# Half of the experts' constant rows summed on VectorE instead of TensorE, and batch 0's attention products moved up

### What is the reference?

```python
def attn(x, g, uv_w, gamma, beta, w_rel, o_w, res_scale):      # x: layernorm of the input, 8 x 512 x 128
    B, L, D = x.shape
    norm = jnp.linalg.norm(x, axis=-1, keepdims=True) * D ** (-0.5)
    xn = x / jnp.maximum(norm, EPS) * g
    uv = jax.nn.silu(xn @ uv_w.T)
    u = uv[..., :E]
    v = uv[..., E:2 * E]
    base = uv[..., 2 * E:]
    base = base[:, :, None, :] * gamma[None, None] + beta
    base = _rope_seq(base)
    q = base[:, :, 0]
    k = base[:, :, 1]
    qk = jnp.einsum('bis,bjs->bij', q, k)
    idx = jnp.arange(L)[None, :] - jnp.arange(L)[:, None] + (L - 1)
    qk = qk + w_rel[idx][None]
    kernel = jnp.square(jax.nn.relu(qk / sqrt_s))
    out = u * jnp.einsum('bij,bje->bie', kernel, v)
    out = out @ o_w.T
    return x * res_scale + out

def ffn(x, gamma, beta, Wr, br, W1, b1, W2, b2):                # 8 experts, H = 128, F = 512, top 2
    residual = x
    xn = (x - mu) * jax.lax.rsqrt(var + LN_EPS) * gamma + beta
    probs = jax.nn.softmax(xn @ Wr + br, axis=-1)
    scores, idx = jax.lax.top_k(probs, K)
    ...
        return jax.nn.relu(xn @ W1_e + b1_e) @ W2_e + b2_e
    ...
    c = jnp.einsum('ef,efh->eh', jax.nn.relu(b1), W2) + b2
    c_total = c.sum(axis=0)
    sel_full = jnp.take_along_axis(full, idx[..., None], axis=2)
    c_sel = c[idx]
    output = jnp.sum(scores[..., None] * (sel_full - c_sel + c_total), axis=2)
    return residual + output

x = x + attn(_layernorm(x), ...)
x = x + ffn(x, ...)
```

### What does the change do?

Experts 0 to 3 keep their products on TensorE, closed by the product with `b2`. For experts 4 to 7 VectorE forms `sums`: in `sums[:, 0]` the sum over the four experts and their four chunks of W2 times max(b1, 0), and in one further plane for each expert the same with min(b1, 0), eight operations of 128 x 128 for each expert. Experts 4 and 5 are summed in the prologue, 6 in the pass of batch 1 and 7 in the pass of batch 2, each of the latter two between `xT_rest` and `gate`. In the pass of batch 2 five TensorE products (`constant_sums`) reduce the planes over the partitions, ahead of `output(2)`; VectorE adds the result to `c_rows` one pass later, and the store and load of `c_rows` follow behind the row copies of batches 2 and 3. In the prologue `attend(0)` is moved up between batch 1's transposes and projections, `output(0)` ahead of batch 2's base projection, `gate(0)` ahead of `xT_rest(2)`, and ScalarE's last square of batch 0 ahead of the evacuation of batch 1's transposes.

```diff
--- before.py
+++ after.py
@@ -124,6 +124,7 @@
         b1_max = sb("b1_max", [P, NE * T])
         b2_rows = sb("b2_rows", [NE, D])
         c_rows = sb("c_rows", [NE, D])
+        sums = sb("sums", [P, 1 + NE // 2, D])
         d_b1 = W1s[:, :, F:]
@@ -242,6 +243,7 @@
         s_pool0 = sem("pool_constants")
         s_wT_ps, s_wT = sem("weights_transposed_psum"), sem("weights_transposed")
         s_b1_ps, s_b1 = sem("b1T_ps"), sem("b1T_step")
+        s_sum = sem("expert_sums")
         s_c_ps, s_c_rows, s_c_out, s_d = sem("c_rows_ps"), sem("c_rows_ready"), sem("c_rows_stored"), sem("d_loaded")
         first_var, first_rstd = sem("first_mean_var"), sem("first_mean_rstd")
@@ -369,11 +371,6 @@
             sp.dma_start(y2[(BATCH - 1) * L * TOPK:, :].rearrange("(a p) d -> p a d", p=P),
                          zrow[:, 0:D].unsqueeze(1).broadcast_to([P, T * TOPK, D])).then_inc(y2_zeroed, 16)
-            sp.wait_ge(s_c_rows, 1)
-            sp.dma_start(c_long, c_rows[:, :]).then_inc(s_c_out, 16)
-            sp.wait_ge(s_c_out, 16)
-            sp.dma_start(d_b1[:, :, 0:D], c_long.partition_broadcast(P)).then_inc(s_d, 16)
-
             def copy_rows(b):
                 sp.wait_ge(xs2_ready, b + 1)
                 after(sp, scattered[b % 2], 16 * TOPK * T * (b // 2))
@@ -381,6 +378,12 @@
             for b in range(BATCH - 2):
                 copy_rows(b)
+                if b == 2:
+                    sp.wait_ge(s_c_rows, 2)
+                    sp.dma_start(c_long, c_rows[:, :]).then_inc(s_c_out, 16)
+                if b == 3:
+                    sp.wait_ge(s_c_out, 16)
+                    sp.dma_start(d_b1[:, :, 0:D], c_long.partition_broadcast(P)).then_inc(s_d, 16)
             def load_block(n):
                 k = n % NSLOT
@@ -705,8 +708,8 @@
             squares(0, 1)
             squares(0, 2)
             scaled_x(1)
+            squares(0, 3)
             evac_xT(1, 1)
-            squares(0, 3)
             silu(1, 0, 1)
             silu(1, 1, 1)
             scaled_x(2)
@@ -803,10 +806,19 @@
                         i = e * T + c
                         nc.tensor.matmul(B_m[0:NE, P:2 * P], b1_cols[:, i, :], W2s[:, i * D:(i + 1) * D],
                                          start=(i == 0), stop=False)
-                if NE - 1 in experts:
+                if NE // 2 - 1 in experts:
                     te.wait_ge(s_ld_b2, 16)
                     nc.tensor.matmul(B_m[0:NE, P:2 * P], ones[0:NE, 0:NE], b2_rows[:, :],
                                      start=False, stop=True).then_inc(s_c_ps, 1)
+
+            def constant_sums():
+                te.wait_ge(s_sum, NE * T)
+                te.wait_ge(pos_step, POS + 1)
+                nc.tensor.matmul(B_m[0:NE, P:2 * P], ones[:, 0:NE], sums[:, 0, :], start=True, stop=False)
+                for e in range(NE // 2, NE):
+                    last = nc.tensor.matmul(B_m[0:NE, P:2 * P], eye8[:, e, :], sums[:, 1 + e - NE // 2, :],
+                                            start=False, stop=(e == NE - 1))
+                last.then_inc(s_c_ps, 1)
             def transpose_x(b):
                 after(te, silu_done, 3 * b - 2)
@@ -881,6 +893,8 @@
                 after(te, pos_step, POS * (b - 1) + 1)
                 if b == 0:
                     te.wait_ge(s_c_rows, 1)
+                if b == 2:
+                    te.wait_ge(s_c_rows, 2)
                 te.wait_ge(xs2_ready, b + 1)
                 for t in range(T):
                     last = nc.tensor.transpose(B_m[:, t * P:(t + 1) * P], rows[:, q % 2, 0, t, 0:D], ident[:, :])
@@ -957,18 +971,17 @@
             constant_rows((1,))
             project_v(0, 0)
             scores(0)
-            constant_rows((2, 3, 4))
+            attend(0, 0, (0, 1))
             transpose_x(1)
-            constant_rows((5, 6))
+            attend(0, 0, (2,))
             project_base(1, 1)
             project_u(1, 1)
-            constant_rows((7,))
-            attend(0, 0, (0, 1))
+            attend(0, 0, (3,))
             transpose_x(2)
-            attend(0, 0, (2, 3))
+            constant_rows((2, 3))
             project_v(1, 1)
+            output(0)
             project_base(2, 2)
-            output(0)
             for n, p, a, r, q in pipeline(te):
                 if a == BATCH - 2:
@@ -999,6 +1012,8 @@
                     project_base(n, q)
                 if a < BATCH - 1:
                     prefix(r)
+                    if r == 1:
+                        constant_sums()
                 else:
                     hidden(0)
                     hidden(1)
@@ -1079,6 +1094,29 @@
                 dve.wait_ge(s_wT, 3)
                 stt(G[:, 1, :], B_o[:, 0:2 * P], w_last[:, :], G[:, 0, :].bitcast(f32), ALU.subtract,
                     ALU.subtract).then_inc(s_wT, 1)
+
+            def expert_sums(e):
+
+                if e == NE // 2:
+                    dve.wait_ge(s_ld_w2, 16)
+                    dve.wait_ge(s_b1, 3)
+                for c in range(T):
+                    i = e * T + c
+                    done = 2 * (i - NE * T // 2)
+                    rows_of_w2 = W2s[:, i * D:(i + 1) * D]
+                    own = sums[:, 1 + e - NE // 2, :]
+                    if done == 0:
+                        ts(sums[:, 0, :], rows_of_w2, b1_max[:, i:i + 1], None, ALU.mult).then_inc(s_sum, 1)
+                    else:
+                        dve.wait_ge(s_sum, done - 1)
+                        stt(sums[:, 0, :], rows_of_w2, b1_max[:, i:i + 1], sums[:, 0, :],
+                                                  ALU.mult, ALU.add).then_inc(s_sum, 1)
+                    if c == 0:
+                        ts(own, rows_of_w2, b1_min[:, i:i + 1], None, ALU.mult).then_inc(s_sum, 1)
+                    else:
+                        dve.wait_ge(s_sum, done)
+                        stt(own, rows_of_w2, b1_min[:, i:i + 1], own,
+                                                  ALU.mult, ALU.add).then_inc(s_sum, 1)
             def ln1_stats(b):
                 link = chain(ln1_step, 3, b)
@@ -1442,14 +1480,16 @@
             ln1_stats(1)
             ln1_apply(1, 1)
             ln1_stats(2)
+            expert_sums(4)
             xT_rest(1, 1)
             ln1_apply(2, 2)
             rope_products(1)
             rope_sums(1)
+            gate(0, 0)
+            xT_rest(2, 2)
             dve.wait_ge(s_c_ps, 1)
             cp(c_rows[:, :], B_m[0:NE, P:2 * P]).then_inc(s_c_rows, 1)
-            xT_rest(2, 2)
-            gate(0, 0)
+            expert_sums(5)
             ln2_stats(0)
             dve.wait_ge(s_dve0, 1)
@@ -1465,6 +1505,10 @@
                 if a == BATCH - 1:
                     next(rest)
                     next(first_table)
+                if r == 2:
+                    dve.wait_ge(s_c_ps, 2)
+                    dve.wait_ge(s_c_rows, 1)
+                    tt(c_rows[:, :], c_rows[:, :], B_m[0:NE, P:2 * P], ALU.add).then_inc(s_c_rows, 1)
                 ln2_apply(r, q + 1)
                 if a == BATCH - 1:
                     last_residual(q)
@@ -1479,6 +1523,8 @@
                 tiles_before(r, top(r))
                 if n is not None:
                     xT_rest(n, q)
+                if a in (1, 2):
+                    expert_sums(5 + a)
                 gate(a, q)
                 if a == BATCH - 1:
                     hidden_relu(0)
```

### Where does the old version spend its time?

How to read it: one execution, slowest core, us unless ns; L and a number is a source line. 1 busy time by engine, 2 the same in 40 slices (tenths; PEclk the granted TensorE clock), 3 DMA queues, 4 the chain that set the end, 5 groups by cost and what they waited for, 6 DMA issues and landing times.

```text
span 313.5 us, 7669 instructions
## 1 busy us (share of the span) xinstructions
PE 304.2 (97%) x2017; PEld 244.9 (78%) x2017; DVE 241.4 (77%) x806; ACT 217.0 (69%) x439; POOL 188.1 (60%) x188
## 2 busy tenths in 40 slices
PE   7899999999999999999999999999999999999996
PEld 6656565757566575755647999989999999999996
DVE  4977569899989999888998778995555555587876
ACT  2688587585757858572553778769888888798761
POOL 5146143188787878867472787877776555455550
PEclk9999999999999999999999999999999999999999
DMA  6995431011010111102043314323443322685744
GB/s 163 264 253 180 127 120 33 0 54 43 32 53 29 60 42 43 45 17 81 20 112 78 88 51 120 97 77 112 108 109 95 87 68 71 166 238 143 238 129 134
DMA packets 40956, 31.20 MB, mean 100 GB/s; under 512 B 5660, under 2 KB 36944, under 8 KB 40916
## 3 DMA queue, kind: packets, MB, share of 16 engines
q1 hardware_dynamic: 35456, 21.88, 26.0%
q0 software_dynamic: 4192, 8.44, 8.0%
q10 hardware_dynamic: 1268, 0.40, 0.6%
HBM read 16.95 MB, written 11.88 MB: 92 GB/s over the span
## 4 chain that ended last, share of the span: by engine, by line
PE 83%; DVE 9%; ACT 3%; issue 3%; DMA 1%; POOL 0%; DVEq 0%; ACTq 0%
PE B_o L933 19%; PE B_uv L922 19%; PE B_o L867 17%; PE B_S L849 5%; PE B_o L876 4%; PE B_uv L839 3%; PE B_uv L831 3%; ACT s_rel L662 3%; PE B_m L892 2%; PE B_xT L823 2%; PE B_m L804 2%; DVE K L1391 1%; PE B_m L886 1%; PE B_xT L915 1%; PE B_S L915 1%
## 5 line engine op out<-in xcount | busy, mean ns | idle before, releaser
L568 POOL DMA_INDIRECT y<-u,xb x67 | 67.7, 1010 | 41.2 <-ACT u L695 30.6
L528 POOL DMA_INDIRECT slots<-rows,pos x64 | 68.4, 1068 | 18.1 <-issue 17.8
L933 PE MATMUL B_o<-W2s,K 128*128 x568 | 75.6, 276 | 1.5 <-DVE acc L1192 0.8
L933 PEld LDWEIGHTS B_o<-W2s,K 128*128 128x128 f32 x568 | 69.0, 192 | 2.7 <-issue 2.5
L867 PE MATMUL B_o<-K,v 128*128 128x512 f32 x128 | 60.4, 598 | 0.0
L922 PE MATMUL B_uv<-xbT,t 128*128 128x128 f32 x288 | 38.0, 275 | 0.0
L867 PEld LDWEIGHTS B_o<-K,v 128*128 128x128 f32 x128 | 22.6, 190 | 18.0 <-issue 17.4
L684 ACT ACTIVATE t<-W1s 128x644 f32 x36 | 26.5, 739 | 13.4 <-DVE yd L1397 12.0
L849 PE MATMUL B_S<-qk 128*128 128x512 f32 x64 | 34.2, 616 | 1.3 <-DVE qk L1158 0.3
L922 PEld LDWEIGHTS B_uv<-xbT,t 128*128 128x128 f32 x288 | 35.0, 192 | 0.5 <-issue 0.5
L1391 DVE TENSOR_TENSOR K<-B_uv,t 128x512 f32<-128x512 f32 x36 | 24.7, 688 | 13.4 <-PE B_uv L922 13.4
(11 more groups left out here) (239 smaller groups left out, 633.9 us busy)
## 6 DMA issues: line engine op xcount, KB each, us to landing
xb<-slots SPq DMA_DIRECT2D x71, 65.0 KB, 1.9
x_all<-L_attn_x SPq DMA_DIRECT2D x8, 256.0 KB, 2.9
W1s<-L_ffn_W SPq DMA_DIRECT2D x1, 2048.0 KB, 9.2
rows<-rows SPq DMA_DIRECT2D x8, 256.0 KB
x_all<-y SPq DMA_DIRECT2D x4, 512.0 KB, 4.6
out<-acc SPq DMA_DIRECT2D x7, 256.0 KB
y<-u,xb POOLq DMA_INDIRECT x67, 2.5
slots<-rows,pos POOLq DMA_INDIRECT x64
```

Of the source, the lines that this page charges most:

```text
L528: pool.indirect_dma_start(out=slots, out_offset=bass.IndirectOffsetOnAxis(ap=pos[:, q % 2, c:c + 1], axis=0), in_=rows[:, q % 2, c // T, c ...
L568: pool.indirect_dma_start(out=y2, out_offset=bass.IndirectOffsetOnAxis(ap=xb[:, k, D:D + 1].bitcast(u32), axis=0), in_=yb[:, k, :], in_off ...
L933: last = nc.tensor.matmul(B_y[n % 2], hT[:, n % 2, c * P:(c + 1) * P], W2s[:, bass.ds(w + c * D, D)], start=(c == 0), stop=(c == T - 1))
```

### What were the times without the change?

| | |
|---|---|
| time, median of 3 runs (lowest to highest) | 316.11 us (315.46 to 316.41) |
| the profiled execution, its time | 315.31 us |
| the profiled execution, its span | 313.5 us |
| TensorE (PE) busy | 304.2 us, 97% |
| VectorE (DVE) busy | 241.4 us, 77% |
| ScalarE (ACT) busy | 217.0 us, 69% |
| GpSimd (POOL) busy | 188.1 us, 60% |
| chain of waits that ended last, by engine | PE 83%, DVE 9%, ACT 3%, issue 3% |
| granted TensorE clock, mean | 1.00 of full |

### What was predicted before the run?

TensorE was taken to bound the kernel where the change acts. Terms -2.5 + 1.1 + 0.4 + 3.2 gave +2.2 us, less some 0.4 us perhaps coming back: 317.9 us, slower, range 315.6 to 319.4.

### Faster or slower?

New time over old: 1.0217, so slower.

| | before | after |
|---|---|---|
| time, median | 315.68 us (8 runs, 315.31 to 316.41) | 322.72 us (8 runs, 321.56 to 323.40) |
| ratio, 95% interval | | 1.0217 (1.0200 to 1.0233) |
| span of the profiled execution | 313.5 us | 319.9 us |
| TensorE busy | 304.2 us, 97% | 305.4 us, 95% |
| VectorE busy | 241.4 us, 77% | 249.0 us, 78% |

The change made the kernel slower by 7.0 us. TensorE has 22 product instructions fewer (1995 against 2017) and is yet no less busy, and the chain that ended last runs through VectorE for 15% of the span. The profiled execution took 321.64 us, less than the median; half of the ten executions on record had a mean clock of 0.995, as it had, and half 0.989 (322.44 to 323.40 us), of which there is no trace.

The account below looks back on a forecast made before the run.

Parts of the forecast that it names:

- TensorE's saving: Four experts' 32 product instructions leave TensorE, 3.7 us; five closing products add 1.2 us; its own work falls about 2.5 us.
- The prologue: Batch 2's transposes wait while ScalarE evacuates batch 1's base and u projections and scales x: an estimated 1.1 us.
- The sums' cost and gate(1): Eight VectorE operations per expert put at 1.75 us; expert 6's delay gate(1), of which about 0.4 us reaches TensorE.
- The closing products' wait: Ahead of output(2), they wait for positions(1), delayed by expert 7's sums to near 79.95: 3.2 us after TensorE was ready.
- The products behind the wait: Closing products and output(2): the sum held 3.2 us for the wait and no term for slower products behind it.
- Only this order of waits matters, not the work: Said of the closing products' wait for positions(1) ahead of output(2), put at 3.2 us.
- Idle time given back later: After the closing products' wait VectorE stands less far behind, so some 0.4 us of TensorE's later idle time may return.

### Why was the prediction wrong in size?

The prediction said slower, 317.9 us; the measured time is 322.72 us, 7.0 us above before and beyond its range of 315.6 to 319.4.

**The main cause.** The change takes the constants of experts 6 and 7 off TensorE, 0.93 us for each expert, and puts 2.05 us for each on VectorE, which has little waiting to fill there: in the kernel before 1.1 us from output(1) to output(2), and 0.45 us in each of the two passes behind. Without these two sums, all else as changed, the kernel took 317.46 us: 5.3 of the 7.0 us are theirs. Two causes can be told apart in one trace of each kernel, from the start of output(0) to that of output(7) (us; the closing products are the five TensorE products that reduce VectorE's sums over the partitions):

| kernel | output(0) | output(7) | between | closing products' wait |
|---|---|---|---|---|
| new order alone, all constants on TensorE | 39.91 | 169.03 | 129.12 | no such products |
| changed, without the two sums | 36.95 | 168.75 | 131.80 | 1.42 |
| changed, the two sums behind `positions`, closing products behind output(3) | 37.29 | 170.61 | 133.32 | none |
| changed, closing products behind output(2) | 37.10 | 170.61 | 133.51 | none |
| changed | 36.83 | 173.43 | 136.60 | 3.45 |

Without the two sums and without a wait the stretch would take an estimated 130.4 us (131.80 less 1.42; 129.12 plus 1.2 for the closing products comes to 130.3). With the sums it takes 133.3 to 133.5 us, behind `positions` or ahead of `gate` alike: about 3 us is VectorE's load. The other 3.1 us, up to 136.60, is the place of the closing products: ahead of output(2) they wait for `positions(1)` behind the sums and `gate`, so that TensorE stands idle for 3.45 us (1.86 us ahead of output(2) with these products behind it) and its clock falls, for another 1.6 us. Of this, the 1.42 us of waiting stays without the two sums. Spread over four passes the sums gave 319.51 us; there they fitted in where VectorE had 1.1 us of waiting and cost 0.85 to 0.9 us of 1.05 where it had 0.45 us, and the closing products waited 1.3 us.

**TensorE's saving: right.** The prediction counted 3.7 us of products removed and 1.2 us added. The five closing products take 1.2 us at the full clock (with TensorE kept busy ahead of them, 79.81 to 80.99).

**The prologue: one wait right, one missing.** The wait of batch 2's transposes for the scaled x was put at 1.1 us; the transposes spread from 0.44 us to 1.3 us behind a wait of 0.3 us, about 1.2 us in all, and the scores of batch 1 start 2.3 us earlier than before. Not counted was that `project_base(2)`, now right ahead of the scores of batch 1, keeps ScalarE on its evacuation when the scores need ScalarE: 0.66 us of waiting. The order alone, with all constants left on TensorE, took 318.38 us against 316.21 us before (ratio 1.0064). That the sums of experts 4 and 5 fall into idle time of VectorE was right but for 0.16 us, which batch 1's base projection waits for VectorE behind the sums of expert 4.

**The sums' cost and gate(1): mis-sized.** Eight operations of one expert, put at 1.75 us, took 2.05 us: from start to start most of them took 0.26 us, so the 1.11 us of four similar ones, doubled, would have been nearer than the deduction for overlap. The wait for `gate(1)` ahead of output(1), forecast at 0.4 us, was 0.70 us.

**The closing products' wait: right.** Forecast 3.2 us, measured 3.45 us; both its ends came 0.6 to 0.7 us earlier than the forecast had them (76.06 instead of 76.76 us, and 79.36 instead of 79.95 us).

**The products behind the wait: this step failed.** The sum kept every product at its duration of before and put the cost of the idle time beyond the wait itself at nothing. Behind 3.45 us without work the closing products and output(2) took 4.68 us from their start to the next scores. With 14 products that nothing uses put into the wait and nothing else changed they took 3.07 us, at a granted clock of 1.00 instead of 0.64, so the idle time cost a further 1.6 us. The Trainium skill, page "TensorE: Matmul & The Clock Gate", section "What's actually happening", says that a clock gate sets TensorE's rate by how busy the engine has been recently; the trace agrees, with 0.64 behind the idle stretch and 1.00 where it was filled.

**"Only this order of waits matters, not the work": wrong.** With the sums moved behind `positions` and the closing products where they waited for nothing, the kernel still took 318.69 us, and the two passes with 2.05 us of sums were 0.98 and 1.89 us longer than with the new order alone. TensorE then waited for VectorE at other places, for 1.9 us of it by the trace.

**Idle time given back later: wrong.** Forecast 0.4 us back; the span shows the reverse. Term by term up to the scores of batch 3, in the trace: -2.3 (up to the scores of batch 1) + 0.7 (scores of batch 1) + 0.9 (the rest of that pass, with the wait ahead of output(1)) + 3.45 + 1.2 (closing products) + 1.6 (clock) = 5.55 us, which is 84.19 - 78.64. The span grew by 6.4 us. Of the other 0.85 us, 0.3 us fall between output(4) and output(5) (18.74 against 18.44 us), 0.1 us in the other passes, and 0.44 us behind output(7), where the traces of all these kernels differ by up to 1.5 us (145.97 to 147.49 us). What they come from was not settled.

The forecast of +1.8 us and the 6.4 us of the trace differ by 4.6 us: 1.6 us of clock, 1.25 us of later time, 0.7 us of batch 1's scores, 0.45 us in the rest of that pass, 0.25 us in the closing products' wait, and 0.3 us up to the scores of batch 1.

### What carries over to other kernels?

Before work goes from the busiest engine to another, look at how long that other engine waits for somebody in the very stretch, not at its busy share: here 91% busy left 0.45 us of waiting in a pass of 18.5 us, and 1.05 us of added work made the pass 0.85 to 0.9 us longer; where there was 1.1 us of waiting, the same work made the pass 0.05 us longer. An operation that an engine sets between two others goes into everything behind it in program order, so follow each new wait to the last instruction that releases it. Where a change leaves TensorE idle for microseconds, look at the granted clock of the stretch behind, and price it apart from the wait.

### What did the runs show of the hardware?

A small VectorE operation can last as long as a GpSimd one. `pick`, with two operands in SBUF, takes 0.22 us in the kernel before; in the run with the sums spread one took
```profile
90.10 1.95 DVE L1285 TENSOR_TENSOR pick<-iota,idf 128x64 f32<-128x64 f32 x1
```
and GpSimd meanwhile ran
```profile
90.67 1.28 POOL L512 TENSOR_TENSOR z<-z,res_rep 128x512 f32<-128x512 f32 x1
```
which ended at 91.95, 0.10 us ahead of it. The Trainium skill, page "SBUF — State Buffer", section "SBUF: two separate sides", says that a VectorE operation with two SBUF inputs and a GpSimd operation that reads SBUF take a shared pair of ports as an exclusive lock: whichever starts first has it for the whole instruction, and the other blocks fully. The trace agrees only in part: `pick` ends right behind GpSimd's operation, but by the trace it began 0.57 us ahead of it, while GpSimd was at the end of a scatter (to 90.65). What held `pick` from its start is not shown. A cast with one operand did likewise in the kernel before: 1.73 us from 72.03, with that GpSimd operation from 72.44 to 73.72.

The same kernel can keep the full clock or lose it: with the closing products behind output(2), two executions had a mean of 1.000 and two of 0.995. The trace, of one with 1.000, shows the full clock behind an idle stretch of 1.86 us.
